# Score products split by the queries' parity, the sort in parts, and output units of the last tiles in gaps

### What is the reference?

```python
xn = layernorm(x)
q = apply_rope((xn @ Wq + bq).reshape(B, T, H, Dh))
kv = ((xn @ Wdown + bdown) @ Wup + bup).reshape(B, T, H, 2*Dh)
k, v = split(kv, 2); k = apply_rope(k)
att = softmax(einsum('bthd,btgd->bthg', q, k) / sqrt(Dh))
a = einsum('bthg,btgd->bthd', att, v).reshape(B, T, D) @ Wout + bout
chosen = argmax(xn @ gate_w.T)
x = x + a + xn + einsum(xn, expert_w[chosen])
```

### Which lines change?

The score product of four tokens and 64 queries becomes two, one for each parity of the head: 32 queries each, written to 32 partitions. The queries of a group now lie side by side in Qx, the keys of one token and parity in runs of eight in Kx, and the evacuations write that layout. The choosing of experts is done in three parts (at steps 16, 30 and 31). The counts of the 64 slices are made by eight small matmuls, and the prefix over slices by a triangular one, in place of six doubling steps on VectorE. The two products that number the slots go from GpSimd to VectorE and ScalarE. The one-hot batches start four slots before step 32, the table is made at its slot 3, the first gathers at slot 5. The rows for gathers are no longer zeroed. The W units of the last two tiles move to other slots.

```diff
-ORDER = ("lat", "gate", "Q0", "Q1", "K0", "K1", "Q2", "K2", "PSP", "PST", "Q3", "K3", "V0", "V1", "W0", "W1",
+ORDER = ("lat", "gate", "Q0", "Q1", "K0", "K1", "Q2", "K2", "PST", "Q3", "PSP", "K3", "V0", "V1", "W0", "W1",
          "V2", "V3", "W2", "W3")
...
-    def q_cols(b, grp):
-        return Qx[b][0:68, :].rearrange("p (x g) -> p g x", g=64)[:, grp]
+    def q_cols(b, par, grp):
+        return Qx[b][0:68, par*2048+grp*32:par*2048+grp*32+32]
...
-        return Kx[b][0:68, :].rearrange("p (o c t g) -> p g t o c", o=2, c=8, t=4)[:, grp]
+        return Kx[b][0:68, :].rearrange("p (o g t c) -> p g t o c", o=2, g=64, t=4)[:, grp]
...
+    def late_w(k, s):
+
+        if k == NT and s < 4:
+            return ((NT - 2, s),)
+        if k == NT and s >= 6:
+            return ((NT - 1, s - 6),)
+        if k == NT + 1 and s == 2:
+            return ((NT - 1, 2), (NT - 1, 3))
+        return ()
+
+    def hot_batches(slot):
+
+        return {-4: (0,), -3: (1,), -2: (2,), -1: (3,), 0: (4, 5), 1: (6, 7)}.get(slot, ())
...
-            g.wait_ge(s_z, 1)
-            for j in range(4):
+            for j in range(NG - 1):
                 gather_hi(j)
-
-        def numbers(b):
-            g.wait_ge(s_he, b + 1)
-            he = HE[b % 2].rearrange("p (s j) -> p s j", s=8)
-            hb = HB[b % 2].rearrange("p (u s j) -> p u s j", u=2, s=8)
-            g.tensor_tensor(hb[:, 0], he, tokv[:, 0:1].unsqueeze(2).broadcast_to([128, 8, NB]), ALU.mult)
-            g.tensor_tensor(hb[:, 1], he, iotaR[:, b*8:b*8+8].unsqueeze(2).broadcast_to([128, 8, NB]),
-                            ALU.mult).then_inc(s_hot, 1)
...
-                if k == NT and s == 7:
+                if k == NT and s == 5:
...
-                        last = t.matmul(SB[n % 2][a2*64:a2*64+64, blk*128+o*64:blk*128+o*64+64],
-                                        q_cols(i % 2, grp), k_cols(i % 2, grp), start=True, stop=True)
+                        for par in range(2):
+                            rows = a2*64 + par*32
+                            last = t.matmul(SB[n % 2][rows:rows+32, blk*128+o*64:blk*128+o*64+64],
+                                            q_cols(i % 2, par, grp), k_cols(i % 2, grp), start=True, stop=True,
+                                            tile_position=(0, rows))
...
+        def slice_counts():
+            db = bank(U["PST"])
+            t.wait_ge(s_const, 1)
+            t.wait_ge(s_oh, 3)
+            for e in range(8):
+                last = t.matmul(db[0:NS, e:e+1], OH[:, :].rearrange("p (s e) -> p e s", e=8)[:, e], ones[:, 0:1],
+                                start=True, stop=True)
+            last.then_inc(s_dense, 1)
+
+        def ranks():
+
+            db = bank(U["PSP"])
+            t.matmul(db[:, 0:8*NS], Ltri[:, :], OH[:, :], start=True, stop=False)
+            t.wait_ge(s_cn, 1)
+            t.matmul(db[:, 0:8*NS], ones[0:NS, :], XN[1][0:NS, :].bitcast(BF16)[:, 0:8*NS], start=False, stop=True)
+            t.matmul(DB[U["PST"] % 3][:, 8:16], ones[0:NS, :], cnt[:, :], start=True, stop=True).then_inc(s_dense, 1)
...
-                if k == NT - 1 and s == 3:
-                    t.wait_ge(s_const, 1)
-                    t.wait_ge(s_oh, 1)
-                    db = bank(U["PSP"])
-                    t.matmul(db[:, 0:8*NS], Ltri[:, :], HI[0][:, 0:8*NS], start=True, stop=True).then_inc(s_dense, 1)
-                    db = bank(U["PST"])
-                    t.matmul(db[:, 0:8*NS], ones[:, :], HI[0][:, 0:8*NS], start=True, stop=True).then_inc(s_dense, 1)
...
-                if w and s == 4:
+                if w and k < NT and s == 4:
...
+                for i, j in late_w(k, s):
+                    w_unit(i, j)
...
-                last = a.activation(Kx[i % 2][:, c*TT:(c+1)*TT].rearrange("p (t g) -> p t g", t=4),
-                                    DB[u % 3][:, (c % 2)*TT:(c % 2)*TT+TT].rearrange("p (g t) -> p t g", t=4),
+                last = a.activation(Kx[i % 2][:, 0:2048].rearrange("p (x c) -> p c x", c=8)[:, c],
+                                    DB[u % 3][:, (c % 2)*TT:(c % 2)*TT+TT],
...
+        def numbers(b):
+            a.wait_ge(s_he, b + 1)
+            for s in range(8):
+                last = a.activation(HB[b % 2][:, (8 + s)*NB:(9 + s)*NB], HE[b % 2][:, s*NB:(s+1)*NB], AF.Copy,
+                                    scale=float(8*b + s))
+            last.then_inc(s_hot, 1)
...
-            dst = Qx[i % 2][:, 0:2048].rearrange("p (c t g) -> p c t g", c=8, t=4)[:, 2*j:2*j+2]
-            src = DB[u % 3][:, :].rearrange("p (c g t) -> p c t g", c=2, t=4)
-            bias = bqc[:, 2*j:2*j+2].unsqueeze(2).unsqueeze(3).broadcast_to([128, 2, 4, 64])
+            dst = Qx[i % 2][:, 0:2048].rearrange("p (g c t) -> p c g t", c=8, t=4)[:, 2*j:2*j+2]
+            src = DB[u % 3][:, :].rearrange("p (c g t) -> p c g t", c=2, t=4)
+            bias = bqc[:, 2*j:2*j+2].unsqueeze(2).unsqueeze(3).broadcast_to([128, 2, 64, 4])
...
+        def choose(lo, hi):
+
+            u = U["gate", hi//2 - 1]
             v.wait_ge(s_df[u % 3], u//3 + 1)
+            if lo == 0:
+                v.wait_ge(s_const, 1)
+            sc3 = SC[:, :].rearrange("p (s x) -> p s x", x=16)[:, lo:hi]
+            a, b = sc3[:, :, 0:8], sc3[:, :, 8:16]
+            shape = [128, hi - lo, 8]
+            iE = iotaE[:, :].unsqueeze(1).broadcast_to(shape)
+            done(v.tensor_tensor(a, a, b, ALU.add))
+            done(v.tensor_reduce(m8[:, lo:hi], a, AX.X, ALU.max))
+            done(v.tensor_tensor(b, a, m8[:, lo:hi].unsqueeze(2).broadcast_to(shape), ALU.is_equal))
+            done(v.tensor_tensor(b, b, iE, ALU.mult))
+            done(v.tensor_reduce(e8[:, lo:hi], b, AX.X, ALU.min))
+            v.tensor_tensor(se(OH[:, :])[:, lo:hi], e8[:, lo:hi].unsqueeze(2).broadcast_to(shape), iE,
+                            ALU.is_equal).then_inc(s_oh, 1)
...
-                v.tensor_copy(es(b)[:, :, 0:k], es(a)[:, :, 0:k])
-                done(v.tensor_tensor(es(b)[:, :, k:NS], es(a)[:, :, k:NS], es(a)[:, :, 0:NS-k], ALU.add))
...
+            v.wait_ge(s_he, b + 1)
+            v.tensor_scalar(HB[b % 2][:, 0:8*NB], HE[b % 2], tokv[:, 0:1], None, ALU.mult).then_inc(s_rk, 1)
...
-            for r in range(3):
-                v.memset(Gr[r][:, :], 0.0)
-            v.memset(Gr[3][:, :], 0.0).then_inc(s_z, 1)
...
+                if k == NT//2 and s == 7:
+                    choose(0, NS//2)
+                if k == NT - 2 and s == 7:
+                    choose(NS//2, NS - 2)
                 if k == NT - 1 and s == 1:
-                    choose()
-                if k == NT - 1 and s == 4:
-                    prefix()
-                if k == NT - 1 and s == 5:
-                    bases()
-                if k == NT - 1 and s == 7:
-                    slots()
-                for b in hot_batches(k, s):
+                    choose(NS - 2, NS)
+                if k == NT - 1 and s == 2:
+                    counts()
+                for b in hot_batches(8*(k - NT) + s):
                     onehots(b)
+                if k == NT and s == 3:
+                    table()
                 if k == NT and s == 5:
-                    table()
-        v.wait_ge(s_scl, NQ)
-        v.wait_ge(s_xs, 2*NT)
-        v.memset(Gr[4][:, :], 0.0)
-        v.memset(Gr[5][:, :], 0.0).then_inc(s_z, 1)
+                    block_experts()
```

More of the change, by code:

```diff
@@ L96, in build_core @@
     iotaE = sb("iotaE", [128, 8], F32)
-    iotaK = sb("iotaK", [128, NS], F32)
     iotaR = sb("iotaR", [128, 128], F32)
@@ L113, in build_core @@
     prf = sb("prf", [128, NS], F32)
-    ebw = sb("ebw", [1, 8*NB], F32)
+    OH = sb("OH", [128, 8*NS], BF16)
+    cnt = sb("cnt", [NS, 8], BF16)
+    nbi = sb("nbi", [128, 8], I32)
     ebf = sb("ebf", [1, NB], F32)
@@ L170, in build_core @@
     GTr = [sb(f"GTr{r}", [128, D], BF16) for r in range(3)]
-    Gr = [HI[0], HI[1], LO[0], LO[1]] + [sb(f"Gr{r}", [128, D], BF16) for r in range(2)]
+    Gr = [HI[0], HI[1], LO[0], LO[1]] + [XN[0][:, r*512:(r+1)*512].bitcast(BF16) for r in range(2)]
     Rr = [sb(f"Rr{r}", [128, D], F32) for r in range(NG)]
@@ L200, in build_core @@
     s_wst = [sem(f"we_stored{r}") for r in range(4)]
-    s_so = sem("sort_step"); s_oh = sem("onehot_done"); s_hot = sem("numbers_of_slots"); s_rk = sem("rank_onehots"); s_he = sem("block_onehots"); s_tbm = sem("table_mm")
-    s_idx = sem("table_done"); s_ebi = sem("block_experts_done"); s_z = sem("gather_rows_zeroed")
+    s_so = sem("sort_step"); s_oh = sem("onehot_done"); s_hot = sem("numbers_of_slots"); s_rk = sem("rank_onehots"); s_cn = sem("slice_counts_masked"); s_he = sem("block_onehots"); s_tbm = sem("table_mm")
+    s_idx = sem("table_done"); s_ebi = sem("block_experts_done");
     s_we = [sem(f"we_loaded{e}") for e in range(8)]
@@ L226, in build_core @@
     NBAT = NS//8
-    def hot_batches(k, slot):
-        return range((slot - 1)*NBAT//4, slot*NBAT//4) if k == NT and 1 <= slot <= 4 else ()
+    def late_w(k, s):
```

(120 more changed lines are left out.)

### What did one profiled run look like?

How to read it: one execution, slowest core, us unless ns; L and a number is a source line. 1 busy time by engine, 2 the same in 40 slices (tenths; PEclk the granted TensorE clock), 3 DMA queues, 4 the chain that set the end, 5 groups by cost and what they waited for, 6 DMA issues and landing times.

```text
span 1496.7 us, 43432 instructions; the slowest of 8 cores (1484.5 to 1496.7 us)
## 1 busy us (share of the span) xinstructions
PE 1385.9 (93%) x15354; PEld 968.6 (65%) x15354; DVE 842.8 (56%) x1373; ACT 693.9 (46%) x1194; POOL 882.9 (59%) x575
## 2 busy tenths in 40 slices
PE   3589999999999999999999999999964789999998
PEld 2377777777777777777777777777743444554444
DVE  5256666666656666666556666666668533333333
ACT  2245665655555665665555555555511122222221
POOL 9346666565666666565665655556525446666665
PEclk9579999999999999999999999999975799999999
DMA  9945877778787878778788644444447399999997
GB/s 170 165 122 108 197 167 173 166 171 180 163 188 163 189 168 179 170 168 181 161 191 167 177 115 132 134 129 135 115 129 212 127 237 187 186 191 181 177 171 123
DMA packets 295387, 245.72 MB, mean 164 GB/s; under 512 B 223086, under 2 KB 228206, under 8 KB 295184
## 3 DMA queue, kind: packets, MB, share of 16 engines
q1 hardware_dynamic: 195824, 170.04, 40.5%
q0 software_dynamic: 96992, 72.90, 34.0%
q10 hardware_dynamic: 2368, 0.01, 0.1%
HBM read 133.01 MB, written 121.14 MB: 170 GB/s over the span
## 4 chain that ended last, share of the span: by engine, by line
PE 67%; DVE 12%; issue 7%; DMA 6%; POOL 3%; ACT 3%; DVEq 0%; another core or an unknown queue 0%; ACTq 0%; SPq 0%; POOLq 0%
PE DB L530 13%; PE SB L603 10%; PE DB L586 8%; PE DB L753 6%; PE DB L541 4%; PE SB L753 4%; PE AVB L633 4%; PE DB L565 3%; PE TB L512 3%; DVE VST L963 3%; DMA WupV<-Wup 2%; PE DB L575 2%; ACT xnT L790 2%; DMA LO<-xh,idx 2%; PE AVB L753 2%
## 5 line engine op out<-in xcount | busy, mean ns | idle before, releaser
L272 POOL TENSOR_TENSOR P<-P,R 128x512 bf16<-128x512 bf16 x128 | 134.3, 1049 | 454.3 <-DVE R L953 454.3
L530 PE MATMUL DB<-xnT,WqS 128*128 128x256 bf16 x2048 | 248.5, 276 | 11.3 <-DMA WqS<-Wq 8.4
L586 PE MATMUL DB<-WoutS,OST 128*128 128x512 bf16 x1024 | 251.3, 390 | 0.7 <-DVE X L936 0.7
L530 PEld LDWEIGHTS DB<-xnT,WqS 128*128 128x128 bf16 x2048 | 197.3, 99 | 39.2 <-issue 15.4
L603 PE MATMUL SB<-Kx,Qx 68*64 68x64 bf16 x2048 | 204.5, 369 | 0.0
L603 PEld LDWEIGHTS SB<-Kx,Qx 68*64 68x64 bf16 x2048 | 179.3, 268 | 24.9 <-issue 16.7
L927 DVE TENSOR_TENSOR Qx<-DB,bqc 128x512 bf16<-128x512 f32 x128 | 88.5, 691 | 183.0 <-PE DB L530 182.3
L586 PEld LDWEIGHTS DB<-WoutS,OST 128*128 128x128 bf16 x1024 | 99.7, 100 | 113.0 <-issue 12.3
L369 POOL DMA_INDIRECT out<-Rr,idx x71 | 113.4, 1597 | 93.2 <-DVE Rr L1137 54.6
L266 POOL TENSOR_TENSOR LO<-XN,HI 128x1024 bf16<-128x1024 f32 x64 | 148.0, 2313 | 22.4 <-ACT HI L784 22.0
L278 POOL TENSOR_TENSOR X<-X,XN 128x1024 f32<-128x1024 f32 x64 | 160.9, 2514 | 0.0
(11 more groups left out here) (149 smaller groups left out, 2201.2 us busy)
## 6 DMA issues: line engine op xcount, KB each, us to landing
X<-x SPq DMA_DIRECT2D x32, 1024.0 KB, 7.0
out<-X SPq DMA_DIRECT2D x64, 512.0 KB, 4.4
xh<-HI SPq DMA_DIRECT2D x64, 256.0 KB, 3.7
vrow<-VST SPq DMA_DIRECT2D x64, 256.0 KB, 3.5
V<-vrow SPq DMA_DIRECT2D x128, 128.0 KB, 3.4
WXS<-ew POOLq DMA_DIRECT2D x64, 256.0 KB, 5.6
WeT<-WXS SPq DMA_DIRECT2D x64, 256.0 KB, 4.3
WeS<-WeT SPq DMA_DIRECT2D x64, 256.0 KB, 5.3
```

Of the source, the lines that this page charges most:

```text
L272: g.tensor_tensor(p3, p3, r3, ALU.mult).then_inc(s_scl, 1)
L530: last = t.matmul(db[:, (c % 2)*TT:(c % 2)*TT+TT], WqS[:, kc*D+c*128:kc*D+(c+1)*128], xnT[i % 2][:, kc*TT:(kc+1)*TT], start=(kc == 0), sto ...
L586: last = t.matmul(db[:, :], OST[i % 2][:, c*TT+h*128:c*TT+(h+1)*128], WoutS[:, c*D+half*512:c*D+half*512+512], start=(c == 0), stop=(c == 7))
```

### How long did it take before?

| | before |
|---|---|
| time, median of 3 runs | 1497.86 us (1497.51 to 1499.84) |
| the profiled execution's own time | 1498.45 us |
| its span, slowest core (8 cores) | 1496.7 us (1484.5 to 1496.7) |
| PE busy | 1385.9 us (93%) |
| DVE / ACT / POOL busy | 842.8 / 693.9 / 882.9 us |
| L603, score products: 2048, busy | 204.5 us, mean 369 ns |
| L603, their weight loads: 2048, busy | 179.3 us, mean 268 ns |
| L633, attention-value products: 4096, busy | 89.1 us, mean 185 ns |

### Faster or slower?

The kernel now needs 1.8% more time.

The change made the kernel slower: 1526.43 us (median) against 1497.86, ratio 1.0176, 95% interval 1.0138 to 1.0214. The forecast was 1397 us. The profiled execution took 1526.43 us, its span is 1524.8 us.

The account below looks back on a forecast made before the run. The prediction took TensorE to set the loop's pace and the sort's VectorE chain to hold the tail. From 1498 us it subtracted 73 for the loop and 28 for the tail, giving 1397 us, range 1366 to 1432.

Parts of the forecast that it names:

- the loop: Steady loop, paced by TensorE: shorter score sets save 88 us, less 15 us for new waits, so 73 us off.
- the tail: Last tiles' sort up to the expert products: earlier choosing, small matmuls for prefix sums and filled gaps save 28 us.
- the term put at nothing: Query and key evacuations in the loop: writing scattered instead of reading scattered was expected to change nothing.
- The score products: TensorE's score sets in the loop: 28 ns a product, 0.88 us a set for 1.57, 88 us over 128 sets.
- The loop's give-back: 15 us taken off the loop's saving for waits on other engines' work when the loop gets 8% shorter.
- The other side: Score products: runs of eight still read slowly, 98 ns each, loop 200 us more, about 1670 us; slower by over 0.2%: 0.04.

### Why was the prediction wrong?

The forecast was 1397 us, 101 us less than before: 73 from the loop, 28 from the tail. The kernel took 1526.43 us, 28.6 more. The main cause is ScalarE's evacuation of the keys. In the new layout it writes single bf16 values 16 bytes apart, and one evacuation of 256 values takes 1537 ns in place of 481; over all 256 of them ScalarE is busy 327.4 us in place of 108.7, 219 us more. With the same keys written in pairs, all else of the change kept, the kernel took 1414.52 us, 0.9421 of before where the change gave 1.0176: 7.5% of the time, about 113 us, hang on that write.

- **The step that failed** is the term put at nothing: the evacuations of queries and keys from PSUM write scattered now instead of reading scattered, and no change was expected from that. For the queries it held: VectorE writes runs of four and takes 691 ns as before. For the keys it did not. Measured alone, ScalarE takes 474 ns for 256 values side by side, 827 at a distance of four elements and 1392 at eight; VectorE takes 1289 at eight. I treated two different write patterns as one.
- **Why it cost so much though ScalarE wasn't full.** It was busy 237 of 320 us in the loop. But the four key units, the groups of products that make a tile's keys, come close together, and their evacuations hold PSUM banks that the next query and output units need. TensorE waited 123 us for them between 72 and 1080 us (69.5 and 53.9), where before it waited 2.7.
- **The clock.** After gaps TensorE's granted clock fell to 0.50 (1.2 GHz) for some 3 us, in most steps of the loop. The loop's ledger per step: TensorE's score products 4.9 us less; its idle time 5.3 us in place of 0.4 (152.0 and 12.4 us of 1008, over 28.5 and 30.1 steps); together nothing. Yet the step went from 33.5 to 35.4 us. Part of the 1.9 us left is the lower clock: a query product's mean rose from 276 to 292 ns, and the stretches of 40 us from 112 to 1032 us had a mean of 0.96 instead of 1.00. That can cost at most 0.04 of 35.4 us, 1.4 us a step (an estimate from these rows), so half a microsecond or more stays unexplained. No run changed the clock alone. The Trainium skill, page "TensorE: Matmul & The Clock Gate", section "HAM oscillation — how this bites in real kernels", says that waits between bursts of products let the engine fall back to the slower clock. The trace agrees in part: 0.50 from 596 us, after four windows of 3 us in which TensorE was busy 0.61, 2.71, 1.67 and 1.53 us; but from 620 to 632 us it was busy 1.41, 1.85, 2.52 and 0.69 us, as little in sum, and kept 1.00.
- **The score products** I had right in direction and too small: 0.69 us saved a set was the estimate, from 28 ns a product. A set takes 0.35 us in place of 1.57, 11 ns a product, 1.22 us saved. At the latent unit's 0.43 ns a column the 64 columns of a product take 28 ns, so products that follow each other at 11 ns overlap; consecutive ones write to four different groups of 32 partitions. The Trainium skill, page "TensorE: Matmul & The Clock Gate", section "Why this matters for your kernels", says that small products whose outputs lie in different groups of 32 partitions run at the same time; the trace agrees, with 11 ns where the columns alone would need 28. The split and the adjacent queries do not bring this alone: with the keys' old layout put back for writing and reading, everything else new, a set took 1.44 us and the kernel 1487.24 us, 0.9882 of before, about what the new sort gives alone (0.9862).
- **The loop's give-back.** The forecast took 15 us off for waits that a shorter loop would bring. The kernel with keys written in pairs has the short sets without the costly evacuation: 1.22 us times 128 sets is 156 us on offer, and against the kernel that had only the new sort (0.9421 against 0.9862 of before) it gained about 66 us. So some 90 us were given back. TensorE waited 33.7 us for the transfers of the keys' mask rows and 26.0 us for the transposes' evacuation between 72 and 960 us (none and 10.8 with the new sort alone), and its granted clock was 0.95 to 0.99 in that stretch; no run separates the shares. That 66 us lie near the forecast's 73 is luck: the saving was too small by 68 us and the give-back by some 75.
- **The tail.** The sort and the stretch before the first expert product were forecast to give 28 us. The new sort alone took 1482.66 us, 0.9862 of before, about 21 us; the stretch from the last latent unit to the first expert product went from 124.4 us to 100.0 there and to 101.1 in the changed kernel. This term was right in kind and a quarter too large.
- **The other side.** I named slow reads of keys in runs of eight as the danger. The reads are fast (0.35 us a set); the danger was what another engine must do to lay the runs out.

### What carries over to other kernels?

When a layout is changed for a reader, price the writer's pattern too, by the size of its runs: here runs of four bf16 took the dense time on both engines, pairs took 710 ns for 512 values where two dense writes of 256 take 948, and single values at 16 bytes took almost three times the dense time. An engine that is far from full can still stop the bottleneck, where its work comes in a burst that holds the buffers; look at the stretch in which its instructions come close together, not at its share. And of a change with two halves, time each alone: here the new sort's gain of 1.4% was hidden under a loss.

### What did the runs show of the hardware?

- Writes of 256 values per partition from PSUM to bf16 in SBUF, ScalarE: stride 1 element 474 ns, 2 elements 546, 4 elements 827, 8 elements 1392, 16 elements 1327; VectorE 424, 444, 723, 1289, 1224. All were measured on an engine running alone. Runs of four, 64 bytes from run to run, cost the dense time (474 and 423). 512 values in pairs took 710 and 692 ns. 256 single f32 values 32 bytes apart took 718 and 615 ns.
- The Trainium skill, page "SBUF — State Buffer", section "Door 1: The DMA port swizzle", says that SBUF is served in lines of 16 bytes and that one can stride up to eight bf16 for free. For TensorE's reading the runs fit the lines: keys in runs of eight, 16 bytes each, took 0.35 us a set, and keys at least 128 bytes apart 1.44; no run read keys at a distance of two to eight elements. For ScalarE's and VectorE's writes the free stride does not hold: a distance of four elements already took 827 ns against 474 on ScalarE and 723 against 424 on VectorE, and the measurement decides.
- 32 score products with strided keys took 1.44 us and 16 twice as wide 1.57 us, so that halving the weights' columns and doubling the products left the time of the set nearly as it was while the keys were strided.
